# Pairwise dot products of 64 features: each Gram product in two parts, without the lower left quarter, in four column tiles of 32

### What is the reference?

```python
def reference(r_x):                      # r_x: (2048, 64, 128) float32
    _IU, _JU = np.triu_indices(64, k=1)
    gram = jnp.einsum('bfd,bgd->bfg', r_x, r_x)
    return gram[:, _IU, _JU]             # (2048, 2016)
```

### What was edited?

A product of 64x64 is now two: rows 0 to 31 of the square with all 64 columns, and rows 32 to 63 with columns 32 to 63. The two write PSUM partitions that differ by 32. The lower left quarter is not computed. VectorE clears the whole of `gram_ps` at the start, which takes the place of the clearing of `zeros`, and the five products of zeros at the start are gone. VectorE's copies, transposes and the packing are as they were.

```diff
-    WARM = 5
+    QF = F // 2
+    assert QF == 32
...
-        zeros = sb("zeros", [P, P])
...
-        zeroed = sem("zeroed")
...
                 for m in range(PAIRS):
                     for h in range(2):
                         xb = xt_sb[:, k % XTS, (2 * m + h) * F:(2 * m + h + 1) * F]
-                        last = nc.tensor.matmul(gram_ps[h * F:(h + 1) * F, k % GS, :, m], xb, xb,
-                                                start=True, stop=True)
+                        for i0 in range(0, F, QF):
+                            p0 = h * F + i0
+                            last = nc.tensor.matmul(gram_ps[p0:p0 + QF, k % GS, i0:F, m], xb[:, i0:i0 + QF],
+                                                    xb[:, i0:F], start=True, stop=True)
                 last.then_inc(grams, 1)
...
-            pe.wait_ge(zeroed, 1)
-            for n in range(WARM):
-                nc.tensor.matmul(gram_ps[:, 0, 0:P // PAIRS, :], zeros[:, :], zeros[:, :], start=True, stop=True)
             pe.wait_ge(ident_ready, 1)
...
-            nc.vector.memset(zeros[:, :], 0.0).then_inc(zeroed, 1)
-            dve.sem_inc(evicted, GS)
+            nc.vector.memset(gram_ps[:, :, :, :], 0.0).then_inc(evicted, GS)
             nc.vector.memset(square[:, :, :, HF * F:SQ], 0.0).then_inc(padded, 1)
```

### Where does the old version spend its time?

One profiled execution on the slowest core, in us unless ns is written; L12 is line 12 of the kernel. 1 busy time (PEld: TensorE's weight loads), 2 busy tenths in 40 slices (PEclk: granted clock), 3 DMA queues, 4 the chain that ended last, 5 costly groups with the idle time before them and its releaser, 6 DMA issues.

```text
span 231.6 us, 14918 instructions
## 1 busy us (share of the span) xinstructions
PE 210.1 (91%) x6154; PEld 199.6 (86%) x6154; DVE 159.0 (69%) x179; ACT 171.4 (74%) x236; POOL 173.1 (75%) x499
## 2 busy tenths in 40 slices
PE   6677899999999999999999999999999999999700
PEld 5676899999999999999999999999999999999700
DVE  0127477788786767677787767676778767666992
ACT  0563379696978877796969787787959597777882
POOL 1000077898979797989979797979889796979980
PEclk9999999999999999999999999999999999999975
DMA  6999689999999999999999999999999999998075
GB/s 173 405 413 377 205 285 348 361 378 390 391 417 413 415 413 413 414 407 416 413 408 397 416 409 413 409 416 413 411 373 375 418 389 415 366 404 231 6 200 156
DMA packets 22878, 83.80 MB, mean 362 GB/s; under 512 B 3152, under 2 KB 3856, under 8 KB 22864
## 3 DMA queue, kind: packets, MB, share of 16 engines
q1 hardware_dynamic: 19184, 69.06, 76.9%
q0 software_dynamic: 3584, 14.45, 17.6%
q10 hardware_dynamic: 96, 0.13, 0.2%
HBM read 67.11 MB, written 16.52 MB: 361 GB/s over the span
## 4 chain that ended last, share of the span: by engine, by line
PE 82%; DMA 8%; ACT 4%; issue 3%; SPq 1%; ACTq 0%
PE gram_ps L222 52%; PE xt_ps L204 31%; DMA x_sb<-x 8%; ACT lower L139 3%; ACT upper L139 1%; ACT xt_sb L260 0%; SPq L178 0%; SPq L174 0%; SPq L173 0%; ACTq L132 0%; SPq L177 0%; ACTq L269 0%; ACTq L257 0%
## 5 line engine op out<-in xcount | busy, mean ns | idle before, releaser
L260 ACT COPY xt_sb<-xt_ps 128x1024 f32<-128x1024 f32 x128 | 123.5, 1016 | 48.4 <-issue 36.3
L222 PE MATMUL gram_ps<-xt_sb 128*64 128x64 f32 x4096 | 134.9, 224 | 3.5 <-issue 3.5
L222 PEld LDWEIGHTS gram_ps<-xt_sb 128*64 128x64 f32 x4096 | 125.7, 138 | 8.1 <-issue 3.8
L308 DVE COPY gram_sb<-gram_ps 128x512 f32<-128x512 f32 x128 | 82.0, 676 | 61.8 <-PE gram_ps L222 61.8
L139 POOL COPY upper<-square 128x216 f32<-128x216 f32 (+7 forms) x197 | 91.5, 464 | 30.0 <-DVE square L318 28.7
L204 PE MATMUL xt_ps<-ident,x_sb 64*128 64x64 f32 x2048 | 80.9, 228 | 3.9 <-DMA x_sb<-x 3.7
L204 PEld LDWEIGHTS xt_ps<-ident,x_sb 64*128 64x128 f32 x2048 | 71.7, 141 | 9.6 <-issue 5.1
L318 DVE STREAM_TRANSPOSE square<-gram_sb 128x2048 f32<-128x2048 f32 x32 | 74.0, 2311 | 5.0 <-ACT upper L139 2.3
L139 POOL COPY lower<-square 128x124 f32<-128x124 f32 (+3 forms) x240 | 69.7, 290 | 3.7
L139 ACT COPY upper<-square 128x252 f32<-128x252 f32 (+4 forms) x75 | 44.0, 587 | 1.1
L120 POOL DMA_DIRECT2D out<-upper x28 | 15.0, 540 | 18.2 <-ACT upper L139 18.2
(11 more groups left out here) (3 smaller groups left out, 0.3 us busy)
## 6 DMA issues: line engine op xcount, KB each, us to landing
x_sb<-x SPq DMA_DIRECT2D x127, 512.0 KB, 8.9
out<-upper POOLq DMA_DIRECT2D x28, 380.0 KB, 6.1
out<-lower POOLq DMA_DIRECT2D x28, 124.0 KB, 7.3
out<-upper SPq DMA_DIRECT2D x2, 380.0 KB, 3.9
out<-upper SPq DMA_DIRECT2D x4, 190.0 KB, 2.6
x_sb<-x SPq DMA_DIRECT2D x2, 256.0 KB, 3.0
out<-lower SPq DMA_DIRECT2D x2, 124.0 KB, 3.7
out<-lower SPq DMA_DIRECT2D x2, 62.0 KB, 2.0
```

The source lines that it names most:

```text
L222: last = nc.tensor.matmul(gram_ps[h * F:(h + 1) * F, k % GS, :, m], xb, xb, start=True, stop=True)
L260: nc.scalar.copy(dst, xt_ps[:, b:b + 2, :, :].rearrange("d h t c -> d h c t")).then_inc(moved, 2)
L308: nc.vector.tensor_copy(gram_sb[:, g % 2, :, m:m + PAIRS], gram_ps[:, k % GS, :, :]).then_inc(evicted, 1)
```

### How long did it take before?

| | before |
|---|---|
| median of three runs | 233.23 us |
| the profiled execution's own time | 233.38 us |
| its span in the trace | 231.6 us |
| TensorE matmul busy | 210.1 us (91%), 6154 records |
| TensorE weight load busy | 199.6 us (86%), 6154 records |
| VectorE busy | 159.0 us (69%) |
| ScalarE busy | 171.4 us (74%) |
| GpSimd busy | 173.1 us (75%) |
| DMA, mean rate | 362 GB/s, 83.80 MB |
| the chain that ended last | PE 82%, DMA 8%, ACT 4%, issue 3% |

### What did the forecast say?

The prediction took TensorE to bound the kernel from about 20 us on, with the DMA close behind. It added 65 us for products on TensorE's path to the 233 us before: about 298 us, range 222 to 325 us.

### What happened to the run time?

Run time went up by 6.6%.

The changed kernel took 248.59 us, the median of four runs (247.75 to 251.19), beside 233.42 us for the kernel before: a ratio of 1.066, 95% interval 1.056 to 1.076. It is slower, by much less than was forecast. The span in the trace went from 231.6 to 247.5 us.

The account below looks back on a forecast made before the run.

Parts of the forecast that it names:

- The step that failed: TensorE's products: records start in order, a pair needs three times of 63 ns, 189 ns, not 126; 64.5 us more.
- The other side named in the prediction: TensorE's products: four tiles don't hold each other up, a pair falls below 126 ns, DMA limits; about 224 us; faster 0.30.
- The term that was waved through: TensorE's loop: being larger, it may add a stall like the 1.96 us of issue near the start; nothing added for it.

### Why was the prediction wrong: four tiles do run side by side, and the loss is in new code?

The forecast was 298 us; the kernel took 248.59 us, against 233.42 us before.

**The main cause.** The change doubles the instructions of the products without making the work longer, and TensorE waits for instructions where it meets them for the first time: in the first turn of its loop (25.4 us instead of 17.3) and in the unrolled code behind it (15.3 instead of 10.8). Together that is 12.5 us of the 15.9 us of span. The number that shows it: with only the first part of each product, so with as many instructions as before but with the same tiles of 32, the same clearing, no products of zeros and the same 3.07 us for two units on TensorE, the kernel took 232.71 us, 0.998 (0.995 to 1.002) of the time before, against 248.59 us for the whole change. That the stalls belong to places in the code is seen from their distance, 125 records of matmuls with their weight loads, and from their moving by exactly ten records when the five products of zeros were put back (248.36 us).

The trace also shows what TensorE waits for. The DMA queue that brings instructions moved ten packets of 16,384 bytes with the change and six before. TensorE's program holds 2,560 matmuls and weight loads with the change and 1,556 before, written out once: 256 and 259 for each packet. Each of the six stalls ends 1.2 to 1.5 us after one of these packets has landed: in the first turn packets landed at 14.73, 20.73, 29.07 and 33.71 us, and TensorE went on at 16.02, 21.99, 30.40 and 35.09 us; behind the loop they landed at 226.23 and 233.58 us, and it went on at 227.77 and 234.82 us. Another one landed at 24.30 us, while TensorE was at work at the lower clock, and there is no stall behind it. In the kernel before, packets landed at 16.13 and 22.27 us, and its two stalls ended at 17.52 and 23.73 us.

The pace matters as well as the number. A step of two units is 160 matmuls in 3.06 us with the change and 96 in 3.17 us before, so the instructions of one packet last for about 2.4 us now and lasted for about 4.1 us before (an estimate from these steps and 125 and 123 records between stalls). Behind the loop packets landed 3.6 to 4.1 us apart in both kernels: the kernel before shows no stall there, the changed one two, of 2.16 and 1.02 us. The code doubled in number but with records twice as far apart (the kernel before with its products cut into halves of 32 moving columns) had stalls of 2.2 us in all.

The Trainium skill, "Runtime: NRT & Kernel Launch", section "Instruction fetch mechanics", says that instructions are refilled in blocks of 16 KiB, 256 instructions, while the current block runs; this case's trace agrees in the size. It also says of the cost of crossing a block that it is "mostly hidden"; here it was not, with stalls of 1.0 to 2.9 us, and the measurement decides.

Of the 8.1 us of the first turn 4.9 us are idle time and 3.2 us slower records: the granted clock was 0.50 (1.2 GHz) from 17.43 to 27.67 us, and 32 transposes took 1.97 us there instead of 1.21. With the five products of zeros put back it was 0.50 for 3.4 us of the first turn, which then took 24.0 us, and the kernel still took 248.36 us. So the lack of zeros is not the cause; how much of the 3.2 us a higher clock would have turned into longer waits was not shown.

**The step that failed: that records start in order, so that a pair of samples needs three record times, 189 ns, and the kernel 65 us more.** The prediction took a record to hold its column tile for about 63 ns and a record on one tile to wait for the start of the one ahead of it on another. The size of one record time was nearly right (60 ns, worked out from four tiles and a spacing of 15.0 ns), but the tiles do not hold each other up so. Two tiles of 32 take a record every 30 ns, four every 15.0 ns, and a pair takes 8 x 15.0 = 120 ns instead of 126. The 65 us do not exist; turns 2 to 6 took 63.2 us instead of 63.6. The three record times also need the records with 32 columns to last half as long as those with 64; with equal lengths, which is what the runs below point to, the same rule would have made it four, 252 ns, further still from the 120 ns measured.

**What the leaving out of the quarter was worth: next to nothing.** A record's time hardly goes by its columns here. With the kernel before and its products cut into halves of 32 moving columns records came 30.3 ns apart on two tiles, with 64 they come 31.6 ns apart; with 32 stationary and 64 moving columns on two tiles they came 30 ns apart. Records with 32 of both were never run by themselves. The Trainium skill, "TensorEngine Tiling (Array Packing)", section "Instruction Overhead", says that a matmul with one moving column has the same latency as one with 60. These runs show the spacing of records and not their latency, and for 32 against 64 moving columns it is nearly the same, 30.3 and 31.6 ns. A pair spread over four tiles is then twice the records at half the spacing, which leaves the time where it was.

**The other side named in the prediction: four tiles that do not hold each other up, the DMA as limit, 224 us.** Its first half came true and its price did not: 120 ns against 126 ns saves 0.1 us in two units, so 0.4 us in a turn of eight, and a turn that waits for no load gained only 0.1 us (12.6 instead of 12.7), because between one turn and the next there are now 0.3 us of issue that the kernel before did not show.

**The term that was waved through: a larger loop may add a stall like one of 1.96 us near the start of the kernel before.** It was named and put into the sum at nothing, though most of the loss is of its kind. It came as six stalls longer than 1 us, 11.3 us in all (2.90, 2.08, 1.03, 2.06, 2.16, 1.02), against two of 3.5 us in all before. That the prediction had the direction right, slower, is luck: its reason was the 65 us that do not exist.

**The late turns, 5.4 us.** From 108 us on TensorE waits about 0.65 us (6.1 us in all) for a load in each turn, and a turn takes 13.5 us instead of 12.6; in the kernel before such waits of 0.2 us began at 165 us, with turns of about 13.1 us. Without GpSimd's stores a late turn of the changed kernel takes 12.6 us, so the waits come from stores and loads sharing the DMA, which both kernels suffer; without those stores the changed kernel and the kernel before took 241.54 and 231.50 us, 10.0 us apart. Why the loads hold a turn to 13.5 us here and to 13.1 before was not settled. With the first part of each product alone such waits began at 101 us, and a turn took 13.1 us; so an early start of the waits does not by itself make a turn 13.5 us. That run had no gap of 0.3 us between turns either, and the gap is about the size of the difference, but no run took it away by itself.

Not tried: why a packet of instructions comes as late as it does. A packet is 0.9 to 1.8 us under way, and TensorE goes on 1.2 to 1.5 us after it has landed, but 2.5 to 4.9 us pass from one landing to the start of the next packet in the first turn of the changed kernel. The loads are not the whole reason: they fill the DMA up to 20 us (its busy share was 0.99 from 16 to 20 us), but behind the loop, from 229.06 to 232.46 us, the share was 0.02, and a stall of 1.02 us still followed.

### What carries over to other kernels?

Count instructions before splitting matmuls: where the records come close together, TensorE can run out of instructions in what it meets for the first time (the first turn of a loop, unrolled code behind it). An idle row that says "issue" near the start of the profile, ending just after a packet of instructions has landed, is the sign that more code will cost more there. Tiles that share TensorE's columns do work side by side, but cutting one product into more tiles gains only if each record's time falls with its columns; between 64 and 32 columns it did not here. A kernel whose TensorE and DMA both stand near full has little to gain from either alone.

### What was not expected of the hardware?

- Records of products came 30 to 31.6 ns apart on two column tiles, with 32 or 64 moving columns and with 32 or 64 stationary ones, and 15.0 ns apart on four; by this a record holds its tile for 60 to 63 ns.
- Alternating pairs on tiles of 32 with pairs on tiles of 64 took 0.51 us for two pairs instead of 0.25 us, and brought the kernel to 356.68 us.
- Stalls of issue stood 125 records apart, moved with ten records put ahead of them, and ended 1.2 to 1.5 us after a packet of instructions had landed.
